# VectorE masks both attention heads, ScalarE's copies move ahead of the last exponential, and layer-norm sums and roots are placed elsewhere

## The edit

The mask matmul of the even head is taken out, and VectorE adds the mask in both heads. In even steps that have a back half, ScalarE copies the first two parts of the other head's turned probabilities ahead of the exponential of the last group. The inverse root of the first layer norm is made from ScalarE's square root, a reciprocal and one refining round, for the first two batches at the end of attention and for the last two within the quantised layer, in place of a bit shift and three rounds. The row sums of the last batch but one move from the last steps of attention to behind it. One part of the experts' router moves by one tile.

```diff
@@ TensorE, scores
-                    last = nc.tensor.matmul(out, qr[:, h, tile], g.kr_lo[:, keys], start=False, stop=h == 1)
-                    if h == 0:
-                        last = nc.tensor.matmul(out[:, q * P:n], g.ident_b[:], g.mask[:], start=False, stop=True)
+                    last = nc.tensor.matmul(out, qr[:, h, tile], g.kr_lo[:, keys], start=False, stop=True)
@@ ScalarE, pair
-                    softmax(j, s % 2, first and s < 2)
-                    if back:
-                        turn(j - 1, (s - 1) % 2, (0, 1, 2))
+                    if back and s % 2 == 0:
+                        softmax(j, 0, first and s < 2, range(NG - 1))
+                        turn(j - 1, 1, (0, 1))
+                        softmax(j, 0, first and s < 2, range(NG - 1, NG))
+                        turn(j - 1, 1, (2,))
+                    else:
+                        softmax(j, s % 2, first and s < 2, range(NG))
+                        if back:
+                            turn(j - 1, (s - 1) % 2, (0, 1, 2))
@@ ScalarE, end of attention
-            mix(B * NP - 1)
+            mix(B * NP - 1, (0,))
+            act.wait_ge(g.under_root, QB * B + 1)
+            nc.scalar.activation(g.norm[2][:, 0:PAIR * QB], g.norm[3][:, 0:PAIR * QB], ACT.Sqrt).then_inc(g.root_ready, 1)
+            mix(B * NP - 1, (1,))
@@ VectorE, maxima
-                    if h:
-                        diagonal = score[i][:, DIAGONALS[i]].rearrange("p (q k) -> p q k", k=P)
-                        nc.vector.tensor_tensor(diagonal, diagonal,
-                                                g.mask[:].unsqueeze(1).to_broadcast([P, len(group), P]),
-                                                ALU.add).then_inc(masked, 1)
-                        dve.wait_ge(masked, NG * pairs_before + i + 1)
+                    diagonal = score[i][:, DIAGONALS[i]].rearrange("p (q k) -> p q k", k=P)
+                    nc.vector.tensor_tensor(diagonal, diagonal,
+                                            g.mask[:].unsqueeze(1).to_broadcast([P, len(group), P]),
+                                            ALU.add).then_inc(masked, 1)
+                    dve.wait_ge(masked, NG * j + i + 1)
@@ VectorE, pair
-                            add(n, b, (2, 3), range(QB) if last and s > 1 else ())
+                            add(n, b, (2, 3), range(QB) if last and s in (3, 5) else ())
@@ VectorE, end of attention
-            norm_factors(nc, g.links, first_part, PAIR * QB, range(1))
-            mix(B * NP - 1)
-            norm_factors(nc, g.links, first_part, PAIR * QB, range(1, 3))
+            norm_variance(nc, g.links, first_part, PAIR * QB).then_inc(g.under_root, 1)
+            sums(B * NP - 2, B - 2, (0,))
+            mix(B * NP - 1, (0,))
+            dve.wait_ge(g.root_ready, 2 * B + 1)
+            norm_inverse(nc, g.links, first_part)
+            mix(B * NP - 1, (1,))
             norm_shift(nc, g.shift[:, 0:PAIR * QB], first_part).then_inc(g.factors_ready, 1)
+            sums(B * NP - 2, B - 2, (1, 2, 3))
@@ new functions
+def norm_variance(nc, chain, space, n):
+    stats, mean_var, _, variance, _, carry = space
+    nc.vector.memset(carry[:, 1:2], 0.0)
+    for t in range(n):
+        last = nc.vector.bn_aggr(mean_var[:, t, :], stats[:, t, :])
+    chain.link(last)
+    return nc.vector.tensor_scalar(variance[:], mean_var[:, :, 1], LN_EPS, None, ALU.add)
+def norm_inverse(nc, chain, space):
+    _, _, inv, variance, spare, _ = space
+    chain.link(nc.vector.reciprocal(inv[:], inv[:]))
+    better_root(nc, chain, variance[:], inv[:], spare[:])
@@ quantised layer, VectorE
-                norm_factors(nc, start, rest, NT - PAIR * QB, range(1, 3) if i else range(1))
-                if i:
+                if i == 0:
+                    norm_variance(nc, start, rest, NT - PAIR * QB).then_inc(ratio_ready, 1)
+                else:
+                    dve.wait_ge(root_ready, ROOTS + 3)
+                    norm_inverse(nc, start, rest)
@@ router
-router_steps = (find_zone, rank_experts, weigh_fallback, choose_weights)
+router_steps = (find_zone, rank_experts, weigh_fallback, drop_fallback, choose_weights)
```

More of the change, by code:

```diff
@@ L806, in front_one, with softmax @@
                     nc.scalar.activation(qr[64:P, 1, :], rot[64:P, :], ACT.Copy).then_inc(rope_hi, 1)
-            def softmax(j, h, first_two):
-                if not first_two:
+            def softmax(j, h, first_two, groups):
+                if not first_two and groups[0] == 0:
                     act.wait_ge(turn_mm, 3 * (j - 1))
-                for i, group in enumerate(GROUPS):
+                for i in groups:
+                    group = GROUPS[i]
                     act.wait_ge(max_ready, NG * j + i + 1)
@@ L823, in turn, with mix @@
                     last.then_inc(turn_hi, 1)
-            def mix(n):
-                for half in range(2):
+            def mix(n, halves=range(2)):
+                for half in halves:
                     act.wait_ge(mix_mm, 2 * n + half + 1)
@@ L880, in front_one, with maxima @@
                                             ALU.subtract).then_inc(q_ready, 1)
-            def maxima(j, h, pairs_before):
+            def maxima(j, h):
                 for i, group in enumerate(GROUPS):
                     dve.wait_ge(score_mm, NG * j + i + 1)
-                    if h:
-                        diagonal = score[i][:, DIAGONALS[i]].rearrange("p (q k) -> p q k", k=P)
-                        nc.vector.tensor_tensor(diagonal, diagonal,
-                                                g.mask[:].unsqueeze(1).to_broadcast([P, len(group), P]),
-                                                ALU.add).then_inc(masked, 1)
-                        dve.wait_ge(masked, NG * pairs_before + i + 1)
+                    diagonal = score[i][:, DIAGONALS[i]].rearrange("p (q k) -> p q k", k=P)
[3 more added lines that the diff above has]
+                    dve.wait_ge(masked, NG * j + i + 1)
                     for q in group:
@@ L926, in add, with sums @@
                 if complete:
-                    for t in complete:
-                        dve.wait_ge(out_added, QB * n + t + 1)
-                        last = nc.vector.bn_stats(g.stats[:, b * QB + t, :], g.res[:, b * QB + t, :])
+                    last = sums(n, b, complete)
                     if b == PAIR - 1 and tiles[-1] == QB - 1:
                         g.links.link(last)
+            def sums(n, b, tiles):
+                for t in tiles:
+                    dve.wait_ge(out_added, QB * n + t + 1)
+                    last = nc.vector.bn_stats(g.stats[:, b * QB + t, :], g.res[:, b * QB + t, :])
+                return last
             first_part = norm_part(g.norm, 0, PAIR * QB)
@@ L949, in use @@
                                     front_one(kind, p, a, index + i)
-                    maxima(j, s % 2, B * p + s // 2)
+                    maxima(j, s % 2)
                     if s % 2 == 0:
@@ L1117, in first_quant_phase @@
         ratio_ready, root_ready = g.under_root, g.root_ready
-        RATIOS, ROOTS = QB * B, 2 * B
+        RATIOS, ROOTS = QB * B + 1, 2 * B + 1
         factors_ready, normed_act = g.factors_ready, g.normed_act
@@ L1165, in read_turns @@
                                              bias=round_bias[:, 1:2]).then_inc(turn_read[side][u], 1)
-                act.wait_ge(ratio_ready, RATIOS + i + 1)
+                act.wait_ge(ratio_ready, RATIOS + 2 * i + 1)
                 nc.scalar.activation(root[:, :, 0:n], ratio[:, :, 0:n], ACT.Sqrt).then_inc(root_ready, 1)
+                if i:
+                    nc.scalar.activation(norm[2][:, PAIR * QB:NT], norm[3][:, PAIR * QB:NT],
+                                         ACT.Sqrt).then_inc(root_ready, 1)
                 for u in both:
@@ L1187, in _ @@
             norm_rows(nc, norm, shift, lambda t: g.res[:, t, :], range(PAIR * QB, NT)).then_inc(normed_act, 1)
-            act.wait_ge(ratio_ready, RATIOS + 3)
+            act.wait_ge(ratio_ready, RATIOS + 4)
             nc.scalar.activation(norm[2][:, 0:QB], norm[3][:, 0:QB], ACT.Sqrt).then_inc(root_ready, 1)
@@ L1305, in _ @@
             nc.vector.tensor_scalar(variance, mean_var[:, :, 1], LN_EPS, None, ALU.add).then_inc(ratio_ready, 1)
-            dve.wait_ge(root_ready, ROOTS + 3)
+            dve.wait_ge(root_ready, ROOTS + 4)
             start.link(nc.vector.reciprocal(inv, inv))
@@ L2276, in weigh_fallback @@
                 row_scale(fallback[:], rs[0])
-                drop_fallback(u)
             def drop_fallback(u):
@@ L2333, in batch @@
                     elif route is not None:
-                        router_steps[f](route)
+                        for step_of in (router_steps[:1], router_steps[1:2], router_steps[2:4], router_steps[4:])[f]:
+                            step_of(route)
                     if u == PAIR and w == E and f == KF - 1:
```

## The program it belongs to

```python
q = rmsnorm(hidden_states @ q_a_w.T, q_a_ln_w) @ q_b_w.T        # 16 heads, 128 + 64 rotary
...
scores = jnp.einsum('bhqd,bhkd->bhqk', query, key_s) * SCALE
causal = jnp.tril(jnp.ones((S, S), bool))
scores = jnp.where(causal[None, None], scores, -jnp.inf)
probs = jax.nn.softmax(scores.astype(jnp.float32), axis=-1).astype(query.dtype)
attn = jnp.einsum('bhqk,bhkd->bhqd', probs, v)
return attn.transpose(0, 2, 1, 3).reshape(B, S, H * VD) @ o_w.T
...
x = _layernorm(x + attention(x))
x = _layernorm(x + smooth_quant_layer(x, fside_BxS2xS2_0, ctx_1024))
x = _layernorm(x + golden_experts(x))
```

## Baseline

| | before |
|---|---|
| median of 3 runs | 2056.72 us (2056.42 to 2058.91) |
| the profiled execution | 2054.52 us, span 2052.7 us |
| TensorE matmul busy | 1974.6 us (96%) |
| VectorE busy | 1338.7 us (65%) |
| ScalarE busy | 823.3 us (40%) |
| GpSimd busy | 681.5 us (33%) |
| TensorE's granted clock | 0.984 of full speed |

### One profiled run, no edit

The page is one execution under the profiler, slowest core; times in us unless marked ns, Lnnn a source line. Parts: engine busy times, 40 slices in busy tenths (PEclk is TensorE's granted clock), DMA queues, the critical chain, the costliest instruction groups (busy, mean ns, idle before and its releaser), DMA issues.

```text
span 2052.7 us, 26977 instructions
## 1 busy us (share of the span) xinstructions
PE 1974.6 (96%) x9625; PEld 1624.2 (79%) x9632; DVE 1338.7 (65%) x2813; ACT 823.3 (40%) x1768; POOL 681.5 (33%) x550
## 2 busy tenths in 40 slices
PE   8899999999999999966899999999999999999997
PEld 7678888888888888854688788878888788888786
DVE  6768787777777777889773445534357754555455
ACT  5444444444444444436442132412334433333332
POOL 2222222222222222212341133223304677666762
PEclk9999999999999999987999999999999999999999
DMA  6000000000000000020211222021202111111101
GB/s 218 14 15 14 15 13 14 13 14 13 14 13 14 13 14 14 21 103 1 93 62 21 83 72 73 11 72 62 72 21 83 42 35 48 41 62 62 62 21 41
DMA packets 63962, 86.61 MB, mean 42 GB/s; under 512 B 16128, under 2 KB 28288, under 8 KB 63872
## 3 DMA queue, kind: packets, MB, share of 16 engines
q1 hardware_dynamic: 50560, 82.27, 11.6%
q10 hardware_dynamic: 13312, 3.15, 0.8%
HBM read 78.07 MB, written 4.19 MB: 40 GB/s over the span
## 4 chain that ended last, share of the span: by engine, by line
PE 47%; DVE 3%; ACT 1%; issue 0%; DMA 0%; ACTq 0%; DVEq 0%
PE ring_bank L91 13%; PE ring_bank L93 13%; PE ring_bank L92 13%; PE side_bank L91 2%; PE side_bank L92 2%; PE side_bank L93 2%; PE side_bank L1665 0%; DVE late_amax L2132 0%; DMA late_quantised_t<-late_quantised_rows 0%; PE side_bank L1719 0%; PE side_bank L1710 0%; DVE ring_bank L2312 0%; DVE h_lo L2314 0%; ACT h_hi L1993 0%; PE side_bank L1650 0%
## 5 line engine op out<-in xcount | busy, mean ns | idle before, releaser
L989 POOL TENSOR_TENSOR qrot_swapped<-qrot_swapped,sin 128x512 f32<-128x512 f32 x31 | 40.2, 1296 | 565.3 <-DVE qrot_swapped L876 565.3
L814 ACT ACTIVATE probs<-score_bank,neg_max 128x512 f32<-128x512 f32 (+3 forms) x256 | 132.7, 525 | 236.9 <-DVE neg_max L893 236.7
L91 PE MATMUL ring_bank<-hi_down,h_hi 128*128 128x512 f32 x512 | 201.5, 394 | 5.0 <-DVE h_lo L2314 5.0
L93 PE MATMUL ring_bank<-hi_down,h_lo 128*128 128x512 f32 x512 | 200.6, 392 | 0.0
L2355 DVE SCALAR_TENSOR_TENSOR res<-ring_bank,weight,res 128x512 f32<-128x512 f32 x128 | 92.1, 747 | 163.6 <-PE ring_bank L93 163.5
L2483 POOL TENSOR_TENSOR lo_gate<-raw_gate,hi_gate 128x512 fp32r<-128x512 f32 x36 | 46.6, 1295 | 379.2 <-ACT hi_gate L1894 377.1
L2312 DVE TENSOR_TENSOR ring_bank<-ring_bank,silu 128x512 f32<-128x512 f32 x72 | 50.2, 697 | 161.3 <-ACT silu L1989 161.0
L91 PE MATMUL ring_bank<-xt_hi,hi_gate 128*128 128x512 f32 x372 | 148.9, 400 | 1.4 <-DVE xt_lo L2228 1.4
L93 PE MATMUL ring_bank<-xt_hi,lo_gate 128*128 128x512 f32 x372 | 145.1, 390 | 0.0
L92 PE MATMUL ring_bank<-xt_lo,hi_gate 128*128 128x512 f32 x372 | 145.1, 390 | 0.0
L893 DVE TENSOR_REDUCE neg_max<-score_bank 128x1 f32<-128x512 f32 (+3 forms) x256 | 118.2, 488 | 32.7 <-PE score_bank L704 29.1
(11 more groups left out here) (482 smaller groups left out, 5700.6 us busy)
## 6 DMA issues: line engine op xcount, KB each, us to landing
raw_gate<-in_w_g SPq DMA_DIRECT2D x16, 1024.0 KB, 5.2
raw_up<-in_w_u SPq DMA_DIRECT2D x16, 1024.0 KB, 7.6
raw_down<-in_w_d SPq DMA_DIRECT2D x16, 1024.0 KB, 5.1
res<-in_x SPq DMA_DIRECT2D x4, 1024.0 KB, 8.9
raw_o<-in_w_o_t SPq DMA_DIRECT2D x8, 512.0 KB, 3.9
out_y<-res SPq DMA_DIRECT2D x8, 512.0 KB, 2.9
x_t<-in_x_t SPq DMA_DIRECT2D x3, 1024.0 KB, 6.2
raw_q<-in_wq_nope SPq DMA_DIRECT2D x8, 384.0 KB, 3.3
```

The source lines that it names most:

```text
L91: nc.tensor.matmul(out, w_hi, x_hi, start=start, stop=False)
L93: return nc.tensor.matmul(out, w_lo, x_hi, start=False, stop=stop)
L814: last = nc.scalar.activation(probs_at(h, q, 0, SEEN[q]), score_at(q), ACT.Exp, bias=neg_max[:, h, q:q + 1], accum_out=row_sum[:, h, q:q + 1])
L989: nc.gpsimd.tensor_tensor(rot_swapped[:], rot_swapped[:], g.sin[:], ALU.mult).then_inc(rope_swapped, 1)
```

## Measured

About level: a run takes 0.26% more time than it did.

The changed kernel takes 2061.89 us (median of 16 runs, 2058.95 to 2063.08) against 2056.27 us (16 runs, 2054.15 to 2058.91): a ratio of 1.0026, 95% interval 1.0019 to 1.0033. It is 5.6 us slower.

A forecast was written before the change was run, and what follows sets the result against it. TensorE was taken as the limit in attention, its matmuls running back to back. 2056.7 us + 10 for attention - 1 for the roots gave about 2065.5 us, range 2045 to 2072; slower 0.59, within 0.2% 0.15, faster 0.26.

The forecast's parts named there:

- Attention: In attention, TensorE waits 0.70 us against 0.38 us saved: 0.32 us longer in each of 31 steps, about 10 us slower.
- The saved mask matmuls: Four mask matmuls leave TensorE in each of 32 even attention steps: 0.38 us a step, 12.2 us in all.
- The new wait: At the last transposes of even steps, TensorE arrives at 5.70 us, the last exponential ends at 6.40: 0.70 us wait.
- Its reason: On ScalarE in even steps, copies of 1.14 us stand before the last exponential, moving its end from 5.26 to 6.40 us.
- VectorE's timing from an odd step: With VectorE masking, even steps' exponentials should run as in the odd step, where the last ends at 5.26 us.
- Other side: Even steps' maxima come early enough that TensorE never waits; all 12 us gained, about 2044 us; faster given 0.26.
- Behind attention: At attention's end and in the quantised layer, ScalarE's square root replaces VectorE's Newton rounds: 1 us gained; router's move nothing.

## Afterwards

### Why the prediction was right, and where its reason was too narrow

Times given as "at" a number of us are counted here from the second score matmul of a step. The second group is the exponentials of score tiles 2 and 0; the mix is the first matmul that mixes the turned probabilities with the values.

**Direction: right. Size: right, in part by luck.** 2065.5 us was forecast, 2061.89 us measured. Attention was forecast to take about 10 us more, 0.32 us in each of 31 steps; its last copy comes 8.23 us later. But the steps do not lose 0.32 us each. In four even steps in a row the mix starts 0.24, 0.09, 0.60 and 0.14 us later than before (the first kind 0.08 us in a later pair of heads): three lose less than was forecast and one nearly twice as much, and the mean, 0.27 us, came out near.

**The saved mask matmuls: right.** They were priced at 0.38 us a step from the difference between even and odd steps (3.35 - 2.97 us). After the change the even step's stretch from the second score matmul to the transposes is 2.96 us.

**The new wait: right in place, its cost too high.** The last exponential was forecast to end at 6.40 us and to stop TensorE for 0.70 us, 0.32 us more than was saved. In the same kind of step the loads of the transposes start at 6.34 us, behind a wait of 0.70 us and 0.26 us later than before. These loads wait in all 31 steps with a back half (28.2 us in all). What the weight loads wait is not all lost to the matmuls, though: before, the mix came 0.37 us behind these loads (6.08 and 6.45 us), now it comes 0.19 us behind them (6.34 and 6.53 us), so in such a step it starts only 0.08 us later. The Trainium skill (PSUM — Partial Sum Buffer, PSUM bank collisions raise a hardware error) says that semaphores must keep TensorE's writes and another engine's reads apart by bank and quadrant of partitions, not by address. That agrees with the wait that the program has here, between an exponential that reads one half of a bank and transposes that write the other; no run here takes it away.

**Its reason: half of it.** The prediction named the copies, 1.14 us ahead of the last exponential, as what stops TensorE. In the changed kernel they do: with only one of the three ahead it takes 2048.06 us. But with none ahead, as before the change, it takes 2063.24 us, since TensorE then waits for `pt_lo` at the mix. The main cause is the mask adds, which cost the time under either of these two orders: with the even head's masks back on TensorE and the new order kept, the kernel takes 2054.35 us, against 2056.27 us before and 2061.89 us after. The attention part of the change alone takes 2062.12 us, so the moved sums and roots are not the cause. On VectorE the even head's adds start the second group's exponentials later, and the last exponential and the copies stand behind these on ScalarE. Four even steps in a row, one of each place in a pair of heads, means in us:

| kernel | second group starts | mix starts | one pair of heads | time |
|---|---|---|---|---|
| before | 3.61 | 6.44 | 100.26 | 2056.27 |
| after | 3.91 | 6.70 | 101.37 | 2061.89 |
| after, copies behind all exponentials as before | 3.91 | 6.65 | 101.29 | 2063.24 |
| after, masks back on TensorE | 3.61 | 6.43 | 100.33 | 2054.35 |
| after, without mask adds in the even head | 3.34 | 6.11 | 99.00 | 2043.96 |
| after, one copy ahead instead of three | 3.91 | 6.20 | 99.43 | 2048.06 |

(The kernel before took 2055.95 and 2056.54 us beside the runs of the lower rows. The starts are differences of timeline rows from the second score matmul of the step; a pair's length is the distance of that matmul from the same one a pair later, 209.20 to 309.46 in the kernel before and 210.02 to 311.39 after.) With all copies on one side of the last exponential the mix follows the second group by 2.7 to 2.8 us, whether the wait stands at the transposes (6.70 - 3.91) or at the mix (6.65 - 3.91); with one copy ahead it follows by 2.3 us (6.20 - 3.91), and the kernel is faster than before. Before, TensorE itself got to the mix at 6.44 us, when the first part of `pt_lo` was ready about 0.1 us before. In the step at 209.20 us of the kernel before, `pt_lo` starts at 5.62 us, and its first piece takes 0.69 us:

```profile
212.83 0.58 ACT L814 ACTIVATE probs<-score_bank,neg_max 128x384 f32<-128x384 f32 x1 [0.93 <-DVE neg_max L893]
...
214.82 1.35 DVE L909 TENSOR_TENSOR pt_lo<-prob_bank,pt_hi 128x512 fp32r<-128x512 f32 x3 [1.64 <-ACT pt_hi L822]
...
215.28 0.37 PEld L719 LDWEIGHTS score_bank<-ident,probs 128*128 128x128 f32 x2
...
215.65 0.48 PE L91 MATMUL mixed_bank<-pt_hi,val_hi 128*128 128x512 f32 x1
```

The two chains were in balance. Freeing TensorE of 0.38 us could give little more than that 0.1 us while ScalarE's chain stayed. With no mask in the even head at all the second group starts at 3.34 us, since the scores come sooner; the adds put it at 3.91 us, 0.57 us later, and 0.30 us later than before. So the mix starts 0.27 us later, a step is 0.28 us longer ((101.37 - 100.26) / 4), and 31 steps make 8.6 us, where 8.23 us were measured at the end of attention. With the masks back on TensorE the mix starts as before; without the mask adds the kernel takes 2043.96 us.

**Why 0.30 us, when most steps lose 0.15.** The prediction took VectorE's timing from an odd step. In the four even steps the second group starts 0.15, 0.15, 0.66 and 0.21 us later. The third follows the step in which VectorE splits the next rotary weights. Its timeline before and after (second score matmul at 258.65 and 259.82):

```profile
259.94 0.88 DVE L481 SCALAR_TENSOR_TENSOR wr_lo<-raw_r,q_gain,wr_hi 128x128 fp32r<-128x128 f32 x3
...
260.73 1.87 DVE L893 TENSOR_REDUCE neg_max<-score_bank 128x1 f32<-128x512 f32 x4
...
262.25 0.58 ACT L814 ACTIVATE probs<-score_bank,neg_max 128x384 f32<-128x384 f32 x1
```

```profile
261.11 0.88 DVE L481 SCALAR_TENSOR_TENSOR wr_lo<-raw_r,q_gain,wr_hi 128x128 fp32r<-128x128 f32 x3
...
261.90 0.29 DVE L895 TENSOR_TENSOR score_bank<-score_bank,mask 128x128 f32<-128x128 f32 x1
...
262.84 0.42 DVE L895 TENSOR_TENSOR score_bank<-score_bank,mask 128x256 f32<-128x256 f32 x1
...
264.08 0.58 ACT L813 ACTIVATE probs<-score_bank,neg_max 128x384 f32<-128x384 f32 x1 [0.35 <-DVE neg_max L900]
...
266.64 0.20 PEld L717 LDWEIGHTS score_bank<-ident,probs 128*128 128x128 f32 x2 [1.18 <-ACT probs L813]
```

Before, four maxima in a row made up for the late start (3.60 us, as in the other steps); now two mask adds stand among them, and TensorE's weight loads wait 1.18 us. The prediction took no price for a mask add of its own. The Trainium skill (VectorE: DVE Perf Modes, The TRN2 errata — SBUF-src ops pay a fixed extra latency per instruction) gives (N + 151) / 0.96 ns for an fp32 `tensor_tensor` add of N columns, measured there at 512 and 2048. An estimate from this formula is 0.29 us for 128 columns and 0.42 us for 256; the rows here, which read and write PSUM, show 0.29 and 0.42 us.

**Other side: the mechanism was there to be had.** The prediction said that the time would be about 2044 us if the maxima came early enough for TensorE never to wait. Without the mask adds, in a kernel that leaves the even head's diagonal unmasked, it is 2043.96 us. The loads of the transposes still wait 0.2 to 0.4 us there, but the mix starts 0.33 us earlier than before (6.11 against 6.44 us). That the number is met so closely is partly chance: in the profiles attention ends 9.56 us earlier than before (875.04 against 884.60 us), and 2 us more come from the stretches behind it, most of it from the quantised layer, which differs as much between kernels with the same code there (72.33 and 70.24 us).

**Behind attention: 1 us was forecast as gained, and no gain is shown.** The last copy of attention is 8.23 us later (884.60 to 892.83 us). From there to the quantised layer's first reduction it is 15.92 us before and 14.62 us after: the four row sums no longer stand ahead of the last `pt_lo`, and the first mix matmul waits 0.85 us for it instead of 2.75 us. Timelines before and after:

```profile
883.75 2.46 DVE L929 BATCH_NORM_STATS2 res_stats<-res 128x6 f32<-128x512 f32 x4
884.60 0.41 ACT L822 ACTIVATE pt_hi<-score_bank 128x256 fp32r<-128x256 f32 x1
...
886.95 0.48 PE L91 MATMUL mixed_bank<-pt_hi,val_hi 128*128 128x512 f32 x1 [2.75 <-DVE pt_lo L909]
```

```profile
892.83 0.41 ACT L821 ACTIVATE pt_hi<-score_bank 128x256 fp32r<-128x256 f32 x1
893.27 0.47 PE L91 MATMUL mixed_bank<-pt_hi,val_hi 128*128 128x512 f32 x1 [0.85 <-DVE pt_lo L916]
...
895.93 1.28 ACT L857 ACT_TABLE_LOAD   x1
```

The new root also brings a table load of 1.28 us on ScalarE into this stretch, and TensorE then waits 2.02 us for the last `mix_lo` instead of 1.41 us. The stretch is 1.30 us shorter all the same here, but not in every kernel with this code: it takes 14.62 us in the kernel after and in the one with the masks back on TensorE, and 16.15 to 16.16 us in the three others, against 15.92 and 15.91 us in the two kernels with the code of before. The kernel with the attention part alone, without all this, is only 0.2 us slower than the whole change.

The quantised layer is 2.01 us shorter in the profiled execution (72.33 to 70.32 us), but that is not shown to be the roots': the kernel with the attention part alone, whose code there is that of before, has 70.24 us. The rest of the span is 1.68 us longer in this pair of profiles, less than the 4 us over which the 16 runs of the kernel after spread. 8.23 - 1.30 - 2.01 + 1.68 is the 6.6 us between the spans.

### What to carry to other kernels

Before work is moved off the bound engine, follow the other chain to the same meeting point and read its slack there: here `pt_lo` was ready about 0.1 us before TensorE asked for it, so most of the 0.38 us taken from TensorE could not be had, and the work's new place was on that very chain. When a wait moves from one instruction to another and the time stays, neither of the two orders is to blame by itself: look for what starts both late, and try the orders in between, as one copy ahead gave 2048.06 us. Do not take a wait of the weight loads for lost time before the start of the next matmul shows it. Take the slack from every kind of step in the period, as one late step of four held over half of the loss (0.60 us of 1.07 us in the starts of the mix).

### What the runs showed of the hardware that was not expected

The quantised layer took longer in the runs with a lower granted clock of TensorE, and identical code there differs from run to run. Busy times by stretch, from the last copy of attention to the first reduction and on to the end of the quantised layer: the kernel before, the one with the attention part alone (same code in both stretches), the kernel after and the one with one copy ahead (same code again):

```profile
900.52:972.85 72.33, 45.97 (x273) 36.30 (x273) 66.89 (x133) 39.26 (x63) 19.70 (x20) 0.76 0.13 45
```

```profile
909.26:979.50 70.24, 45.45 (x275) 35.70 (x273) 66.11 (x134) 38.85 (x63) 19.71 (x20) 0.81 0.14 46
```

```profile
892.83:907.45 14.62, 10.39 (x49) 8.11 (x50) 12.05 (x36) 8.74 (x14) 0.00 (x0) 1.00 0.00 1
```

```profile
880.09:896.24 16.15, 11.93 (x49) 9.25 (x50) 12.18 (x35) 8.73 (x14) 0.00 (x0) 0.89 0.00 1
```

The columns are the stretch, its length, busy us of PE, PEld, DVE, ACT and POOL, the granted clock as a share of 2.4 GHz (a mean of the stretch, in which both levels, 1.2 and 2.4 GHz, occur), and the share and GB/s of DMA. At 0.76 the layer took 72.33 us and at 0.81 70.24 us. In the other kernels it took 70.24 to 70.34 us at 0.81 to 0.83, and 71.75 us at 0.74 (masks back on TensorE), so the mean clock does not rank the two longest; which of the two, clock or length, follows the other is not shown. The tail of attention took 14.62 us at full clock and 16.15 us at 0.89, where part of the projection ran at 1.2 GHz after TensorE had waited 2.01 us for the last `mix_lo`. The kernel after waited 2.02 us in the same place and kept the full clock, so which of the two levels is granted there is not decided by that wait alone. Such a difference of 1.5 to 2 us is as large as what the moved sums and roots could show.
